# Two of GpSimd's mixing matrices are built between the products of the first block

**Profile.** One profiled execution on the slowest core, in us unless ns is written; L12 is line 12 of the kernel. 1 busy time (PEld: TensorE's weight loads), 2 busy tenths in 40 slices (PEclk: granted clock), 3 DMA queues, 4 the chain that ended last, 5 costly groups with the idle time before them and its releaser, 6 DMA issues. The chain is left out here.

```text
span 490.1 us, 6746 instructions
## 1 busy us (share of the span) xinstructions
PE 465.1 (95%) x2037; PEld 371.9 (76%) x2037; DVE 392.0 (80%) x595; ACT 283.8 (58%) x529; POOL 340.6 (69%) x276
## 2 busy tenths in 40 slices
PE   5989999999999999999999999998999789999997
PEld 3868888878887888887788887876687567777775
DVE  3789999989999799999988999895699776262431
ACT  5556687657666766676766656655468734243210
POOL 2886897669999878999977998885478893110000
PEclk9989999999999999999999999999999979999999
DMA  8463543340000002000002000020100001011112
GB/s 319 147 216 125 178 167 103 156 187 2 1 1 1 1 1 88 0 2 0 0 3 93 27 0 1 1 88 0 65 2 0 1 1 43 21 44 43 66 43 86
DMA packets 11316, 28.45 MB, mean 58 GB/s; under 512 B 1264, under 2 KB 1776, under 8 KB 10000
## 3 DMA queue, kind: packets, MB, share of 16 engines
q1 hardware_dynamic: 11136, 27.76, 16.3%
q10 hardware_dynamic: 144, 0.26, 0.1%
HBM read 23.82 MB, written 4.19 MB: 57 GB/s over the span
## 5 line engine op out<-in xcount | busy, mean ns | idle before, releaser
L898 DVE SCALAR_TENSOR_TENSOR acc<-psum,kc,acc 128x512 f32<-128x512 f32 x336 | 235.4, 745 | 20.4 <-PE psum L423 18.6
L423 PE MATMUL psum<-mixed,wgu 128*128 128x512 f32 x896 | 246.4, 393 | 2.5 <-DVE wd L960 2.5
L423 PEld LDWEIGHTS psum<-mixed,wgu 128*128 128x128 f32 x896 | 167.8, 189 | 40.5 <-DVE wd L960 3.3
L435 PE MATMUL psum<-hid,wd 128*128 128x512 f32 x448 | 140.5, 398 | 11.2 <-POOL hid L798 9.1
L810 POOL TENSOR_TENSOR resid<-resid,part 128x512 f32<-128x512 f32 x112 | 144.8, 1293 | 2.1 <-ACT part L599 2.0
L587 ACT ACTIVATE acc<-psum,kc 128x512 f32<-128x512 f32 x112 | 76.8, 687 | 66.4 <-PE psum L423 55.1
L792 POOL TENSOR_TENSOR acc<-acc 128x512 f32<-128x512 f32 x56 | 74.2, 1325 | 54.9 <-ACT acc L579 53.5
L435 PEld LDWEIGHTS psum<-hid,wd 128*128 128x128 f32 x448 | 84.4, 191 | 33.4 <-issue 7.4
L909 DVE SCALAR_TENSOR_TENSOR resid<-psum,kc,resid 128x512 f32<-128x512 f32 x112 | 83.1, 743 | 0.2
L599 ACT ACTIVATE part<-psum,kc 128x512 f32<-128x512 f32 x112 | 76.4, 682 | 2.5 <-PE psum L435 2.5
L798 POOL TENSOR_TENSOR hid<-acc,hid 128x512 fp32r<-128x512 f32 x56 | 72.4, 1294 | 0.7 <-ACT hid L592 0.7
(11 more groups left out here) (103 smaller groups left out, 324.6 us busy)
## 6 DMA issues: line engine op xcount, KB each, us to landing
load<-codes SPq DMA_DIRECT2D x22, 256.0 KB, 3.6
resid<-codes SPq DMA_DIRECT2D x20, 256.0 KB, 3.3
load<-x_rows SPq DMA_DIRECT2D x4, 1024.0 KB, 5.8
resid<-x_phase SPq DMA_DIRECT2D x4, 1024.0 KB, 5.8
out<-part SPq DMA_DIRECT2D x16, 256.0 KB, 2.0
load<-lora_a SPq DMA_DIRECT2D x1, 1024.0 KB, 4.8
load<-k_raw SPq DMA_DIRECT2D x4, 256.0 KB, 3.2
load<-lora_b SPq DMA_DIRECT2D x1, 1024.0 KB, 4.8
```

The source lines that it names most:

```text
L423: last = pe.matmul(t, wgu_v[:, it, kind, g, :], mixed_v[:, tb % 2, half, g, :], start=(half == 0), stop=(half == 1))
L435: last = pe.matmul(t, wd_v[:, it, c, :], hid[:, u % HBUF, half, :], start=(half == 0), stop=(half == 1))
L898: dve.scalar_tensor_tensor(a, bank(name, u, g), sgu[:, u % IT, kind, g:g + 1], a, ALU.mult, ALU.add).then_inc(freed["dve"], 1)
```

**Timings so far.**

| what | value |
|---|---|
| time, median of 3 | 491.75 us (490.28 to 491.99) |
| the profiled execution's own time | 491.9 us |
| its span in the trace | 490.1 us |
| TensorE matmul busy | 465.1 us, 95% |
| VectorE busy | 392.0 us, 80% |
| GpSimd busy | 340.6 us, 69% |
| ScalarE busy | 283.8 us, 58% |

**Computes.**

```python
att = jax.nn.softmax((h @ W2 + b2) / T, axis=-1)          # h: a small MLP on cond_128
agg_w = jnp.einsum('bk,koi->boi', att, weight[..., 0])    # one 32x32 mixing matrix a sample
agg_b = att @ bias_k
mixed = jnp.einsum('boi,bih->boh', agg_w, x) + agg_b[:, :, None]
gate = jax.nn.silu(jnp.dot(mixed, gate_proj))             # weights are int codes, scales, zeros
x = x + jnp.dot(gate * jnp.dot(mixed, up_proj), down_proj)
```

**Change tried.** GpSimd builds only tb 1's matrices ahead of its loop. The four steps of tb 2 stand at the ends of units 2 (the product), 3 (first add) and 4 (the other two adds), and those of tb 3 at the ends of units 8, 9 and 10. The bias of block tb now waits until the matrices of all blocks up to tb + 1 are there, since `terms` and the bias share their place.

```diff
+TERMS_AT = {2: ((2, 0),), 3: ((2, 1),), 4: ((2, 2), (2, 3)), 8: ((3, 0),), 9: ((3, 1),), 10: ((3, 2), (3, 3))}
...
         def bias(eng, tb):
 
-            if tb == 1:
-                eng.wait_ge(agg_ready, TB)
+            if tb:
+                eng.wait_ge(agg_ready, min(tb + 2, TB))
             if tb > 1:
                 eng.wait_ge(ab_lo, tb)
...
-            for tb in range(1, TB):
-
-                ins = mixing_terms(pool, tb)
-                for half in (4, 2, 1):
-                    pool_steps += 1
-                    ins.then_inc(pool_chain, 1)
-                    pool.wait_ge(pool_chain, pool_steps)
-                    to = terms[:, :, :, 0:half] if half > 1 else agg[:, 4 * tb:4 * tb + 4, :].unsqueeze(3)
-                    ins = pool.tensor_tensor(to, terms[:, :, :, 0:half], terms[:, :, :, half:2 * half], ALU.add)
-                ins.then_inc(agg_ready, 1)
-                pool.wait_ge(agg_ready, tb + 1)
+            def mixing_step(tb, n):
+
+                half = 8 >> n
+                if n == 0:
+                    pool.wait_ge(agg_ready, tb)
+                    mixing_terms(pool, tb).then_inc(pool_chain, 1)
+                    return
+                pool.wait_ge(pool_chain, 3 * (tb - 1) + n)
+                to = terms[:, :, :, 0:half] if half > 1 else agg[:, 4 * tb:4 * tb + 4, :].unsqueeze(3)
+                pool.tensor_tensor(to, terms[:, :, :, 0:half], terms[:, :, :, half:2 * half], ALU.add)\
+                    .then_inc(pool_chain if half > 1 else agg_ready, 1)
+
+            for n in range(4):
+                mixing_step(1, n)
+
...
                 if LAG <= u < UNITS + LAG:
                     add_down(u - LAG, 1)
+                for step in TERMS_AT.get(u, ()):
+                    mixing_step(*step)
```

More of the change, by code:

```diff
@@ L771, in _ @@
             pool.wait_ge(keep_in, 16)
-            pool_steps = 0
             pool.wait_ge(memsets, 3)
```

**After the run.** About level: a run takes 0.26% less time than it did.

The kernel with the change takes 489.82 us (median of 21 executions, 488.47 to 490.37), the kernel before 490.41 us (21 executions beside them, 490.18 to 491.99). The ratio of the means is 0.9974, with a 95% interval of 0.9964 to 0.9983: faster by 0.26%, or about 1.3 us. The medians alone differ by only 0.6 us. The executions of the kernel before fall into two groups, 13 at 490.2 to 490.5 us and 8 at 491.8 to 492.0 us, and the trace shown of before is of one in the upper group. The profiled execution after took 490.03 us, with a span of 488.2 us against 490.1 us.

A forecast was written before the change was run, and what follows sets the result against it. The prediction took TensorE, busy 95% of the span, as the bound. Removing the stop (2.1 us) and the clock loss after it (about 1.0 us) gave 3.1 us, for 488.7 us, range 487.2 to 490.8 us.

The forecast's parts named there:

- the first product waits for the matrices, and TensorE for its low half: Before the first down matmul: GpSimd's matrices delay its product to 29.46 us; moving two blocks removes TensorE's 2.13 us stop.
- the clock fell after the stop: After TensorE's early stop: 3.40 us at 0.66 of full speed, about 1.15 us lost, about 1.0 us counted as gain.
- the moved work just fits: Units 2 to 5: products up to 1.5 us late, within 1.6 us; at most some tenths lost where block 1's bias follows.
- the work fits from unit 8 on: From unit 8 on: mixing matmuls lengthen the units, so GpSimd's moved steps fit.
- the gain lasts to the end: After the first down matmul: TensorE runs without a gap, so the 3.1 us gain lasts to the end.
- the one given 0.65: Whole kernel: the outcome class faster by over 0.5%, chance 0.65.

**Why the prediction was right and where it was too large.**

The main cause of the result: the kernel before let TensorE stand still for 2.1 us at about 31 us, since GpSimd had all three blocks of mixing matrices ahead of its first product. The change moves two of them behind it and so takes that wait away; moving one is enough. With one block moved alone, to units 8 to 10, GpSimd is free 2.51 us before the product's input arrives, the first down matmul starts at 30.30 us in place of 32.86 us, and the trace ends 4.0 us earlier. Of these 4.0 us, 2.4 us (487.95 us, its quickest execution, against 490.3 to 490.5 us) remain against the executions of before in the lower group, which by their times do not have the early fall of the clock. The median of this run is 489.01 us.

Point by point:

- That the first product waits for the matrices, and TensorE for its low half, was right. After the change the product is released by ScalarE's silu (27.24 us plus 0.63) and the wait of 2.13 us is gone; the matmuls gained 2.32 us there, 2.1 were forecast. The trace's row named VectorE as the releaser; the low half that had ended 0.1 us ahead was the true one.

- That the clock fell after the stop, and would give about 1.0 us back: the mechanism was right, and it is the first term that was mis-sized. In the traced pair it gave 1.6 us, 1.5 of which stayed. The forecast took the loss from the stage up to 36.3 us alone, but the clock was low until 37.4 us, as the next stage of the trace before still shows (0.95):

```profile
36.30:48.50 12.20, 12.20 (x52) 9.99 (x51) 10.96 (x17) 7.26 (x13) 8.02 (x8) 0.95 0.39 129
```

More important, only some executions of the kernel before seem to have this loss: 10 of 25 stand at 491.75 to 492.05 us, and with eight extra matmuls in the wait, which itself stayed, none of 12 did. The prediction took one trace for all executions. In the traced one, matmuls start 0.43 us apart in the slow stretch and 0.23 us else, nearly a factor of two. The Trainium skill, page "TensorE: Matmul & The Clock Gate", Part 1, has a clock with two rates, half and full, and says that the number of slow matmuls at a kernel's start varies from run to run of one kernel. The traces agree on the rates, and on the start (full speed came first at 16.4 to 17.6 us in four traces); a fall in mid-kernel that comes in some executions only is what the runs here add.

- That the moved work just fits, with at most some tenths lost where the bias of block 1 follows: the place was right, the size too small. It cost 0.75 us in the trace of the change, at the down matmul that reads unit 4's low half. The forecast had the products up to 1.5 us late, within a margin of 1.6 us; with the bias (1.04 us) right behind the last steps, unit 4's product came 2.3 us after its silu, and the difference is the loss. With four steps alone in units 2 to 4 the loss was 0.73 us; with the same four in units 8 to 10 there was none. That the work fits from unit 8 on was right. The room is small because GpSimd's four operations a unit, about 1.25 us each, fill 5.1 of a first-block unit's 6.4 us. A subtraction of 128x512 takes GpSimd 1.30 us, and VectorE 0.69 us (with one input in PSUM). The Trainium skill, page "GPSIMD Engine Reference", section 3.1, gives GpSimd about twice VectorE's time for an add of two inputs; the trace's two times agree.

- That the gain lasts to the end, as TensorE runs without a gap from there: right for what was won, as the matmuls of the change lead by 2.07 us at 60 us and by 1.86 us at the end. What it missed is that the wait had also been a buffer. GpSimd's chain of matrices ahead of the first product does not read the weight codes, so a late code tile changed little: with that tile used 1.44 us later, the kernel before took 490.46 us against 490.56 us. With the wait gone, the same two spare loads move the first down matmul by 2.13 us and the last by 2.15 us: 0.87 us by the late codes, and 1.26 us as TensorE came to its full clock only at 20.0 us, in place of 16.4 us. In the change's own trace a tile that landed later cost 0.82 us at the start, and the mixing matmuls behind it another 0.14 us. Had both been as before, that execution would have gained about 1 us more (an estimate from these two steps).

- The sum: 3.1 us was forecast, from 491.75 us, and about 1.3 us was measured (means). The clock's share counts only in some executions (1.5 us in 8 of 21 is 0.6 us on average), the late low half takes 0.75 us, and a late start up to 1 us. With 2.3 us for the wait this gives 2.3 + 0.6 - 0.75, or about 2.1 us without a late start, and 1.1 us with one like the traced one; 1.3 us lies between. That 489.82 us still lies well inside the forecast range of 487.2 to 490.8 us is partly luck: the base was taken 1.3 us too high (491.75 against a median of 490.41 us), which offset part of the gain taken too large. The change measured, 0.26%, lies in the class within 0.5%, which had been given 0.29, and not in the one given 0.65.

Left open: why the code tile lands and the clock first rises at different times, and how often in the timed executions. Only the profiled ones were traced, and that the 2 us spread of the changed kernels comes from the one or the other is argued from the delayed loads, not shown; no run separates the two.

**What to carry to other kernels.**

Move only as much work off a critical start as is needed to free it, and into units that have room on that engine: here one block of two was enough, and in units 8 to 10 it cost nothing, while in units 2 to 4 it cost 0.7 us. A wait that sets the time also hides whatever else is late ahead of it, so its removal is worth its length only when the next thing in line is early. Before a clock loss seen in one trace is booked as a gain, look whether the times of many executions fall into groups, and read the trace on to where the clock has risen again.

**What the runs showed of the hardware.**

A single idle stretch of 2.1 us ahead of otherwise dense matmuls split the executions of one kernel into two groups 1.5 us apart, 10 of 25 in the upper one; with the stretch filled, or taken up by a delay ahead of it, none of 12 was in it. In the traced one the granted clock fell to the lower of TensorE's two levels only after the work had been taken up again, at 34.0 us by the trace's clock record: the stage from 30.7 to 32.9 us, which holds the idleness, still shows 1.00, and the matmuls at 33.40 us still start 0.23 us apart. Eight matmuls whose results are thrown away kept the clock at 1.00, with the wait unchanged.

At the start of the program the clock first rose to full speed at 16.4 to 17.6 us in four traces, in which TensorE had stood still for 1.4 to 1.7 us up to 13.3 to 13.6 us. In two others, in which it had stood still for 2.17 and 2.43 us up to 14.2 us, the clock rose at 18.07 and 20.04 us, and as neither kernel has a wait behind it, the first down matmuls stood 0.93 us apart.
